# Keys scaled by beta made feature-major in a four-layer kernel: a TensorE product and a VectorE multiply in place of a token-major multiply, four transposes and a copy

## The diff under test

Scaled keys are formed in the feature-major layout from `kn`. TensorE multiplies the sigmoid `sbt` with the block matrix `mean64`, which gives beta's mean per head, repeated over the head's 64 features, in bank 2; VectorE multiplies it with `kn` into `kq[:, 0]`. The token-major product into `bkt`, its four transposes and ScalarE's copy are taken out. `bcol` stays, for v. The Gram product's wait and those of `qd` and `nkd` follow.

```diff
--- before.py
+++ after.py
@@ -238,7 +238,6 @@
         xp = carve(PN)
         sa = carve(PN)
         sbt = carve(PN)
-        bkt = carve(TILES, P)
         kq = carve(2, PN)
         kn = carve(PN)
         dec = carve(PAIR, P)
@@ -960,9 +959,6 @@
                     v.wait_ge(G["bcol_ready"], e + 1)
                     v.tensor_tensor(bv[pe_], bank[3][:].rearrange("p (a d) -> p a d", d=D1),
                                     bcol[:].rearrange("p a h -> p (a h)").unsqueeze(2).to_broadcast([P, SOLVES, D1]), ALU.mult).then_inc(G["bv_ready"], 1)
-                    v.wait_ge(G["kqt_ready"], 2 * (e + 1))
-                    v.tensor_tensor(bkt.rearrange("p a (h d) -> p a h d", d=D1), kqt[:, :, 1, :].rearrange("p a (h d) -> p a h d", d=D1),
-                                    bcol[:].unsqueeze(3).to_broadcast([P, TILES, H1, D1]), ALU.mult).then_inc(G["bk_ready"], 1)
                 if dense:
                     v.wait_ge(G["tok2"], n + 1)
                     stats(n, 1, 0, bank[0])
@@ -988,15 +984,19 @@
                     merged(5)
                 if rest:
                     normalise(r, 0, 1, bank[6], y_tok)
+                if entry:
+                    v.wait_ge(G["kq_ready"], 2 * e + 1)
+                    v.wait_ge(G["kq_tr"], 3 * (e + 1))
+                    v.tensor_tensor(kq[:, 0, :], kn, bank[2][:], ALU.mult).then_inc(G["bk_ready"], 1)
                 if dense and more(n):
                     v.wait_ge(G["tok1"], n + 2)
                     stats(n + 1, 0, 0, bank[0])
                 if entry:
                     second = lambda x: x.rearrange("p (b c t) -> p b c t", b=PAIR, c=CH)[:, :, 1, :]
                     v.wait_ge(G["dec_ready"], PAIR * (e + 1))
-                    v.wait_ge(G["kq_ready"], 3 * e + 2)
+                    v.wait_ge(G["kq_ready"], 2 * (e + 1))
                     v.tensor_tensor(qd[pe_], second(kq[:, 1, :]), dec, ALU.mult).then_inc(G["nq_ready"], 1)
-                    v.wait_ge(G["kq_ready"], 3 * e + 3)
+                    v.wait_ge(G["bk_ready"], e + 1)
                     v.scalar_tensor_tensor(nkd[pe_], second(kq[:, 0, :]), -1.0, dec, ALU.mult, ALU.mult).then_inc(G["nq_ready"], 1)
                 if dense and more(n):
                     normalise(n + 1, 0, 0, bank[0], x_tok)
@@ -1260,8 +1260,6 @@
                 if dense:
                     a.wait_ge(ln_tr[0], 2 * n + 2)
                     a.activation(x2T[alt[0]], bank[1][:], ACT.Copy).then_inc(G["x2_ready"], 1)
-                if entry:
-                    feature_major(2, kq[:, 0, :], bank[2])
                 if inverse:
                     turned(5)
                 if rest:
@@ -1738,9 +1736,8 @@
                     turn_t(4)
                     a_times_t(5)
                 if entry:
-                    pe.wait_ge(G["bk_ready"], e + 1)
-                    pe.wait_ge(G["kq_ready"], 3 * e + 1)
-                    to_features(bkt, bank[2])
+                    pe.wait_ge(G["kq_ready"], 2 * e + 1)
+                    mm(bank[2][:], K("mean64"), sbt).then_inc(G["kq_tr"], 1)
                 if inverse:
                     t_times_m(5)
                 if dense and more(n):
@@ -1750,7 +1747,8 @@
                 if rest:
                     turn(r, 0, 1, y_tok, bank[7], bank[1] if emptying else None)
                 if entry:
-                    pe.wait_ge(G["kq_ready"], 3 * (e + 1))
+                    pe.wait_ge(G["kq_ready"], 2 * (e + 1))
+                    pe.wait_ge(G["bk_ready"], e + 1)
                     gram(0)
                 if inverse:
                     a_times_t(6)
```

## The computation

```
xp = silu(causal_conv(x @ in_proj_w.T) + conv_b)
q = l2norm((xp @ W_q.T).reshape(B, T, 2, 64))
k = l2norm((xp @ W_k.T).reshape(B, T, 2, 64))
v = (xp @ W_v.T).reshape(B, T, 2, 64)
alpha = sigmoid(xp @ W_alpha.T + b_alpha).reshape(B, T, 2, 64).mean(-1)
beta  = sigmoid(xp @ W_beta.T + b_beta).reshape(B, T, 2, 64).mean(-1)
# per token t:
S = alpha * (S - beta * (S k) k^T) + beta * v k^T
out = S q
```

## Where the time went without the edit

| | |
|---|---|
| time, median of 3 (lowest to highest) | 936.4 us (936.26 to 937.88) |
| time of the profiled execution | 934.97 us |
| its span | 933.2 us |
| TensorE matmul busy | 766.5 us, 82% |
| VectorE busy | 631.9 us, 68% |
| ScalarE busy | 296.4 us, 32% |
| GpSimd busy | 369.5 us, 40% |
| mean granted TensorE clock | 0.928 of full speed |

### Its profile

How to read it: one execution, slowest core, us unless ns; L and a number is a source line. 1 busy time by engine, 2 the same in 40 slices (tenths; PEclk the granted TensorE clock), 3 DMA queues, 4 the chain that set the end, 5 groups by cost and what they waited for, 6 DMA issues and landing times.

```text
span 933.2 us, 11304 instructions
## 1 busy us (share of the span) xinstructions
PE 766.5 (82%) x3778; PEld 502.6 (54%) x3778; DVE 631.9 (68%) x1569; ACT 296.4 (32%) x467; POOL 369.5 (40%) x420
## 2 busy tenths in 40 slices
PE   9878787879788988888768787979898888869694
PEld 6434344434445755556334474757666675747473
DVE  2588888887766676665334576777778877666452
ACT  3623332333251430021323514343433433312110
POOL 0476666776778798754001111111112112111000
PEclk9889998999897999989889799999999999979797
DMA  7101010101010100000000000000000001010100
GB/s 226 24 1 23 1 22 1 22 1 22 1 23 1 24 0 1 1 0 1 0 1 0 7 6 6 8 17 7 19 6 3 20 2 22 1 23 1 23 11 13
DMA packets 63157, 13.82 MB, mean 15 GB/s; under 512 B 52976, under 2 KB 62400, under 8 KB 62848
## 3 DMA queue, kind: packets, MB, share of 16 engines
q1 hardware_dynamic: 63104, 13.18, 7.0%
HBM read 7.93 MB, written 5.24 MB: 14 GB/s over the span
## 4 chain that ended last, share of the span: by engine, by line
PE 27%; issue 24%; DVE 23%; POOL 15%; DMA 4%; ACT 3%; SPq 2%; POOLq 0%; DVEq 0%; ACTq 0%
PE bank L1285 18%; PE bank L1426 4%; DVE S L774 3%; POOL Z L597 3%; POOL Z L594 3%; PE bank L1432 3%; DVE Z L766 2%; DVE work L864 2%; POOL rn L645 2%; POOL rstdF L638 1%; DVE work L903 1%; DVE work L900 1%; DMA work<-blocks 1%; SPq L523 1%; DVE work L916 1%
## 5 line engine op out<-in xcount | busy, mean ns | idle before, releaser
L1285 PE MATMUL bank<-work 128*128 128x128 f32 (+4 forms) x1280 | 150.7, 291 | 49.6 <-DVE work L925 14.8
L1285 PEld LDWEIGHTS bank<-work 128*128 128x128 f32 (+2 forms) x1280 | 126.0, 179 | 92.0 <-issue 21.2
L1285 PE MATMUL bank<-work,C 128*128 128x256 f32 (+5 forms) x432 | 155.6, 465 | 13.0 <-DVE work L726 6.2
L1426 PE MATMUL bank<-Z,C 128*128 128x512 f32 x160 | 93.4, 668 | 38.9 <-POOL Z L594 38.9
L1285 PEld LDWEIGHTS bank<-work,C 128*128 128x128 f32 (+1 forms) x432 | 82.9, 203 | 68.9 <-issue 33.8
L594 POOL TENSOR_TENSOR Z<-S,work 128x576 f32<-128x576 f32 x80 | 100.1, 1251 | 47.6 <-DVE S L774 46.5
L774 DVE TENSOR_REDUCE S<-Z 128x64 f32<-128x320 f32 (+1 forms) x176 | 106.9, 608 | 13.0 <-DVE Z L770 0.5
L638 POOL TENSOR_TENSOR rstdB<-vepsB,halfpow 128x4 f32<-128x4 f32 x16 | 16.1, 1008 | 189.1 <-DVE vepsB L859 189.1
L597 POOL TENSOR_TENSOR Z<-S,work 128x320 f32<-128x320 f32 x96 | 75.8, 790 | 37.7 <-DVE S L774 37.2
L1432 PE MATMUL bank<-Z,C 128*128 128x256 f32 x192 | 67.4, 435 | 22.9 <-POOL Z L597 22.7
L766 DVE TENSOR_TENSOR Z<-bank,work 128x512 f32<-128x512 f32 x80 | 54.6, 682 | 26.6 <-PE bank L1426 26.2
(11 more groups left out here) (189 smaller groups left out, 1352.8 us busy)
## 6 DMA issues: line engine op xcount, KB each, us to landing
values<-work SPq DMA_DIRECT2D x8, 256.0 KB, 2.3
work<-values SPq DMA_DIRECT2D x32, 64.0 KB, 3.0
out_dram<-work SPq DMA_DIRECT2D x8, 256.0 KB, 2.3
xtb<-in_xT_dram SPq DMA_DIRECT2D x1, 1792.0 KB
C<-in_consts_dram SPq DMA_DIRECT2D x1, 1280.0 KB
blocks<-work SPq DMA_DIRECT2D x64, 8.0 KB, 1.5
work<-blocks SPq DMA_DIRECT2D x64, 8.0 KB, 1.7
W<-in_mats_dram SPq DMA_DIRECT2D x1, 768.0 KB
```

The lines of the kernel that those rows point to most:

```text
L1285: return pe.matmul(o, w, x, start=start, stop=stop)
L1426: nc.tensor.matmul(bank[h][:].rearrange("p (n y) -> p n y", y=RANK), K("sum8"), Z4[h][:, :, :, 0:RANK].rearrange("p b v y -> p (b v) y"), ...
```

## On the chip

About level: a run takes 0.5% more time than it did.

The changed kernel takes 940.71 us (median of 22 runs, 935.58 to 949.57) beside 936.9 us of the kernel before (22 runs, 932.72 to 942.4). The ratio is 1.005 with a 95% interval from 1.003 to 1.0071: slower by 2.8 to 6.7 us, 4.7 us in the middle (the medians alone lie 3.8 us apart). Single runs of one kernel scatter more than that, so the cause is read from single iterations of the trace.

A forecast was written before the change was run, and what follows sets the result against it. It took one chain on which TensorE and VectorE take turns as the bound: 0.42 + 0.69 = 1.11 us, times five is 5.6 us, plus 0.9 us for three other iterations, 6.5 us, 942.9 us; predicted 942.5 us, range 938.6 to 944.8.

The forecast's parts named there:

- The removed token-major multiply saves nothing in full iterations: Second half, full iterations: without VectorE's 0.68 us multiply, its wait for TensorE grows from 0.15 to about 0.8 us; no gain.
- A loop bounded by VectorE's total: Strongest way to no slowdown: 0.68 us exchanged for 0.69 us, TensorE's excess hidden, 936.5 us; within 0.2% had chance 0.09.
- ScalarE's removed copy: Full iterations: ScalarE's third copy was followed by idle time, so removing it gains nothing.
- The product costs 0.42 us on the chain: TensorE, ahead of products VectorE awaits: 512-column f32 product (1.02 us) replaces four transposes (0.60 us), adding 0.42 us per iteration.
- The multiply costs its length: VectorE, between normalisation and the next pair's statistics: 128x512 multiply from PSUM adds 0.69 us per iteration.
- The wait for GpSimd behind it: After the next pair's statistics, VectorE's 0.56 us wait for GpSimd's power does not shrink, since the whole sequence moves.
- TensorE's first Gram product: It waits about 0.1 us for VectorE's new multiply, hidden behind the same shift.
- The count of iterations: Second half: five full iterations with all four pairs live, each 1.11 us longer, 5.6 us together.
- the last one: Last iteration with an entry, without statistics: estimated 0.5 us longer.
- The first iterations: Two early iterations with an entry, TensorE less queued and the removed 0.68 us coming back: 0.2 us longer each.

## Review

### Why the prediction was right

It said 942.5 us (938.6 to 944.8) from 936.4 us before, slower with 0.85; the changed kernel took 940.71 us, a ratio of 1.005 (1.003 to 1.0071), some 4.7 us more. Its own terms add up to 6.5 us, 942.9 us. The mechanism was right, and three of its terms were too large.

**Main cause.** In the second half TensorE and VectorE wait for each other in turn, and the change takes work off VectorE where VectorE waits anyhow and puts work on both engines where the other one waits. In a full iteration TensorE's 512-column product costs 0.42 us and VectorE's multiply 0.60 us. Iterations at full clock took 49.06 and 49.02 us before the change and 50.26 us after it. With only VectorE's multiply moved into an earlier wait of VectorE they took 49.49 and 49.97 us (the second waited 0.33 us longer for a DMA); with only four transposes of the unscaled keys in the product's place, 49.74 us; with both, 49.03 and 49.01 us.

**The removed token-major multiply saves nothing in full iterations: right.** VectorE's wait for TensorE ahead of the second four scans went from 0.15 to 0.76 us. The kernel before without that multiply had 0.77 us there and no shorter full iterations (ratio 1.0019, 0.9989 to 1.005). All of its 0.68 us lay in front of a wait. A loop bounded by VectorE's total, which the prediction named as the way to no slowdown, would have given 0.994 there, and no change for the changed kernel. ScalarE's removed copy (0.60 us) saved nothing either, as predicted: the kernel with both edits has no such copy, and its full iterations are as long as before.

**The product costs 0.42 us on the chain: right.** The two records of the product take 1.02 us, the four transposes took 0.60 us; VectorE's wait behind them, ahead of a subtraction in the inverse, went from 0.64 to 1.06 us, and back to 0.64 us with transposes in its place. Two operations differ on the critical chain by just the difference of their rows where TensorE has work queued on both sides of them, as here: from 703.8 to 709.0 us before it is busy for 5.20 us of 5.20, and from 701.3 to 708.0 us after for 6.67 us of 6.70, both at a granted clock of 1.00.

**The multiply costs its length: right in kind, too large in size.** The prediction took 0.69 us for the multiply between the normalisation and the next pair's statistics; the statistics came 0.60 us later. The 0.69 us is the row's duration, and VectorE's next operation starts some 0.08 us before a row ends (706.30 + 0.68 = 706.98, the next starts at 706.90). An added operation costs the distance between starts. The wait for GpSimd behind it did not shrink (0.56 us before and after), as predicted. TensorE's first Gram product did wait about 0.1 us for the multiply, as predicted: it starts 0.69 us after the transposes ahead of it, where it was 0.59 us.

**The count of iterations: off.** The prediction gave five iterations the full 1.11 us. The last of them has no next pair, so behind the multiply there are no statistics and no wait for GpSimd's power of the variance. There VectorE's wait for TensorE's Gram products absorbs 0.51 us of what was added. That wait before, and after:

```profile
808.53 1.29 DVE L916 TENSOR_TENSOR work<-bank,work 128x512 f32<-128x512 f32 x2 [1.16 <-PE bank L1285]
```

```profile
809.84 1.29 DVE L915 TENSOR_TENSOR work<-bank,work 128x512 f32<-128x512 f32 x2 [0.65 <-PE bank L1283]
```

That iteration and the one after it pay 0.42 + 0.60 - 0.51 = 0.5 us each. The prediction had this figure for the last one only.

**The first iterations: off in sign or near zero.** It gave the first two iterations with an entry 0.2 us each. In the first one no queue of TensorE stands in the way. From the scaling of v to the next pair's statistics it takes 515.26 - 503.70 = 11.56 us before and, with the multiply moved, 513.64 - 502.23 = 11.41 us, at about the same granted clock (0.85 and 0.86 in that iteration): the removed multiply brings 0.60 us, the product takes back 0.45 us. Before, and with the multiply moved:

```profile
503.70 0.69 DVE L961 TENSOR_TENSOR work<-bank,bcol 128x512 f32<-128x512 f32 x1 [0.20 <-PE bank L1285]
...
515.26 0.89 DVE L853 BATCH_NORM_STATS2 statF<-bank 128x6 f32<-128x128 f32 x4 [4.74 <-PE bank L1285]
```

```profile
502.23 0.69 DVE L960 TENSOR_TENSOR work<-bank,bcol 128x512 f32<-128x512 f32 x1 [0.20 <-PE bank L1284]
...
513.64 0.89 DVE L852 BATCH_NORM_STATS2 statF<-bank 128x6 f32<-128x128 f32 x4 [0.57 <-PE bank L1284]
```

In the second, 0.36 and 0.07 us are gained and 0.43 us lost, and the new multiply hides in a wait. The changed kernel's second iteration is nevertheless 0.50 us longer, as VectorE waited 0.69 us longer for TensorE ahead of the scaling of v; there TensorE's granted clock was 0.71, and 0.94 before. With the multiply moved, where that stretch ran at 1.00, there is no such wait, so it is left out of the sum.

The sum by what was measured: 4 x 1.02 + 2 x 0.5 - 0.15 = 4.9 us, ratio 1.0053, inside the interval; the prediction's sum was 6.5 us. No miss cancelled another, since each made the sum too large.

**The granted clock** was the other rival, which the prediction left out. It sets much of a single run's time: over the 22 runs of the changed kernel those at a lower clock were on the whole the longer ones (0.912 with 945.17 us, 0.937 with 935.59 us). Before the change an iteration at 0.97 lasted 0.93 us more than one at 1.00 (49.95 and 49.02 us), though 0.38 us of that was a longer wait for a DMA. The clock is not needed for the slowdown, since iterations at the same clock differ between the kernels: 50.26 and 49.02 us at 1.00, 51.04 and 49.95 us at 0.97. The mean over runs was 0.926 for the changed kernel and 0.927 for 31 runs of the kernel before; at 4.3 us for 0.01, a straight line through the runs of the kernel before and of the four edited ones, that is an estimated 0.5 us. The page "TensorE: Matmul & The Clock Gate" of the Trainium skill says in Part 1 that the point at which the clock switches varies between runs of the same kernel; the runs fit this, as the mean granted clock of the changed kernel went from 0.912 to 0.937 over its 22 runs, but where it switched is on record for one execution of each kernel only.

**What stays open.** The totals as they are put more on the product than the trace does. With the multiply moved, putting transposes for the product took the ratio from 1.0044 to 0.9956, some 8 us, while 0.42 us in eight iterations is 3.4 us. Both ratios have intervals of about 0.6%, and the kernel with both edits also ran at a higher mean clock (0.930 beside 0.925). By the same straight line, an estimate for equal clock from 77 runs, the product costs 4.4 us there (2.5 to 6.3), and the late place of the multiply, with transposes in both kernels, 2.2 us (0.3 to 4.0), beside 4 x 0.60 + 2 x 0.09 = 2.6 us by the trace. The kernel with both edits lies 2.1 us below the kernel before (0.5 to 3.6). So at equal clock the totals agree with the trace within their scatter. Why the clock differed between these runs was not asked.

### What to carry to other kernels

Removed work is worth what is left of it after the next wait on its engine; added work costs its start-to-start distance wherever another engine waits for what comes behind it. So replacing an operation by an equal one (0.68 for 0.68 us on VectorE) is not neutral if it moves from before a wait to behind one; the same multiply placed inside the existing wait of 1.06 us cost nothing in full iterations. Four 128x128 transposes (0.60 us) are cheaper on TensorE than one 512-column float32 product (1.02 us). The page "TensorE: Matmul & The Clock Gate" (Part 4, PE-mode transpose) of the Trainium skill says that a transpose puts its output into PSUM, so that a copy by VectorE is needed after it. In the trace before, the copy out of PSUM is there, made by ScalarE in 0.60 us after 1.52 us of idle time; its going saved nothing. With transposes in the product's place, VectorE's multiply read them from PSUM in 0.68 us without a copy.

### What the runs showed of the hardware that was not expected

The time that `blocks`, the DRAM buffer through which small diagonal blocks are rearranged, takes out and back by DMA differed between like iterations of one execution. In full iterations of the kernel before, VectorE waited 1.48 us for it at a granted clock of 1.00 and 1.86 us at 0.97, and with the multiply moved 1.53 and 1.86 us in two iterations at 1.00, so the clock does not account for it. In the kernel without the token-major multiply it reached 2.21 us. The rest of the iteration moved with it, by 0.38 and by 0.72 us. Such a difference between two iterations is as large as the product's cost, and has to be taken out before they are compared.
